# The attention and routing stage of a mixture-of-experts layer in a new order on all engines

### What is the reference?

```python
tau = sigmoid((x[:, -1, :] @ W.T + b) / 10 - 3)          # per batch and feature
h = norm * depthwise_conv(x, powers of tau, length 128)   # (16, 623, 128)
src = layernorm(h)
q, k, v = src @ Wq + bq, src @ Wk + bk, src @ Wv + bv     # 8 heads of 16
qm, km = elu(q) + 1, elu(k) + 1
attn = (qm @ (km.T @ v)) / (qm @ sum(km) + 1e-6)          # linear attention
x1 = ln(src + attn @ Wo + bo, g1, be1)
h = h + ln(x1 + relu(x1 @ W1 + b1) @ W2 + b2, g2, be2)
logits = layernorm(h) @ router_w.T + router_b             # 8 experts
p = softmax(top 2 of logits)
out = h + sum over the two of p * ((silu(h1) * h2) @ fc2.T + b),  h1, h2 = layernorm(h) @ fc1.T + b
```

### What does the change do?

The parts of a step stand in a new order in each engine's queue, and some belong to another step. In TensorE's queue, for example, attention from q on now works on batch i - 2 (before i - 1), the feed-forward part on i - 3 (before i - 2), the transposes of h and of src on i - 1 (before i), and the prefix sums for the slots on i - 5 (before i - 4). The engines' steps are counted apart: VectorE takes the moments of h of batch i in its step i, and TensorE transposes that h in its step i + 1. In the table each entry is a part of a step, with its batch behind it.

| engine | order before | order after |
|---|---|---|
| GpSimd | row numbers and sends (7) i-5, h + be2 i-1, send i-5, power r2 i-3, send i-5, power h i, n2 * g2 i-3, send i-5, power r1 i-1, power h2 i-3 | power r1 i-2, row numbers and sends (6) i-5, one power for r2 i-3 and h i, sends (2) i-5, n2 * g2 i-3, sends (2) i-5, power h2 i-3 |
| TensorE | x i, kv i-1, n1 i-2, n3 i-4, q i-1, km v i-1, logits i-4, num i-1, h i, attn i-1, proj i-1, ffn2 i-2, prefix i-4, src i, ffn2 i-2; ffn1 i-2 in between | n1 i-3, h i-1, q i-2, km v i-2, num i-2, src i-1, attn i-2, proj i-2, prefix i-5, ffn2 i-3, x i, ffn2 i-3, n3 i-4, kv i-1, logits i-4; ffn1 i-3 in between |

VectorE's and ScalarE's queues are ordered anew in the same manner. Besides the order:

- ScalarE's copy of h to hkeep and GpSimd's in-place addition of be2 become one addition by VectorE from PSUM to hkeep, in two instructions (512 and 128 columns).
- The moments of h are taken from PSUM, and no longer from hkeep.
- The variances of r2 and of h lie side by side, and one power of 128 x 10 replaces two of 128 x 5.
- The row numbers are advanced in place in n3x by 4T, for which the constants are set up once; the second sum, into dest, is gone.
- The 48 transposes of the experts' weights, in 12 groups, come after the pipeline and no longer in its last steps. They go through three banks of psB, and ScalarE alone copies them out.

```diff
-        def pipeline(eng, step, drain=None):
+        def pipeline(eng, step):
...
-
-                if drain and B < i < B + 4:
-                    for n in range(4 * (i - B - 1), 4 * (i - B)):
-                        drain(n)
...
+            def inv_std_2h(b):
+
+                new, old = live(b), live(b - 3)
+                if old:
+                    need(pool, s["r2_moments"], b - 2)
+                    need(pool, s["n2_ready"], b - 3)
+                if new:
+                    need(pool, s["h_moments"], b + 1)
+                    need(pool, s["src_ready"], b)
+                lo, hi = 0 if old else NT, 2 * NT if new else NT
+                if lo < hi:
+                    nc.gpsimd.tensor_tensor(rstd_2h[:, lo:hi], mv_2h[:, lo:hi, 1], neg_half[:, lo:hi], ALU.pow).then_inc(s["r2h_rstd"], 1)
...
-                    nc.gpsimd.tensor_tensor(n3x[:, 1 - par, :, :, D + 1].bitcast(i32), dest[:], dest_step[:], ALU.add).then_inc(s["dest_set"], 1)
-                    nc.gpsimd.tensor_tensor(dest[:], dest[:], dest_step[:], ALU.add).then_inc(s["dest_ready"], 1)
...
-                    nc.gpsimd.tensor_tensor(hb, hb, bc(be2_bc), ALU.add).then_inc(s["hb_ready"], 1)
...
+                    to = n3x[:, 1 - par, :, :, D + 1].bitcast(i32)
+                    nc.gpsimd.tensor_tensor(to, to, dest_step[:], ALU.add).then_inc(s["dest_set"], 1)
...
-                    nc.scalar.activation(hkeep[:, bass.ds(b * TP, 512)], psA[:, 0, :], ACT.Copy)
-                    nc.scalar.activation(hkeep[:, bass.ds(b * TP + 512, 128)], psA[:, 1, 0:128], ACT.Copy).then_inc(s["h_kept"], 1)
...
+                    statistics(pair(psA, 0, 1), stats_h).then_inc(s["stats_h_done"], 1)
+                    steady(dve, s["stats_h_done"], b + 1)
+                    moments(mv_h, stats_h).then_inc(s["h_moments"], 1)
...
+                    for t0, n, ps in ((0, 4, psA[:, 0, :]), (4, 1, psA[:, 1, 0:128])):
+                        last = nc.vector.tensor_tensor(hkeep[:, bass.ds(b * TP + t0 * 128, n * 128)].rearrange("p (t n) -> p t n", n=D),
+                                                       ps.rearrange("p (t n) -> p t n", n=D), be2_bc[:].unsqueeze(1).broadcast_to([128, n, D]), ALU.add)
+                    last.then_inc(s["hb_ready"], 1)
...
+            for n in range(12):
+
+                need(pe, s["fc_put"], n - 2)
                 for c in range(4):
                     raw = tile(fc1T, n * 4 + c) if n < 8 else tile(fc2T, (n - 8) * 4 + c)
-                    last = nc.tensor.transpose(psB[:, n % 2, c * 128:(c + 1) * 128], raw, ident[:])
+                    last = nc.tensor.transpose(psB[:, n % 3, c * 128:(c + 1) * 128], raw, ident[:])
                 last.then_inc(s["fc_transposed"], 1)
```

More of the change, by code:

```diff
@@ L405, in step @@
             def step(i, par):
-                cuts = (3, 3, 7) if isinstance(i, int) and i == B + 2 else (7, 8, 9)
-                if isinstance(i, int) and i == 1:
-                    pool.wait_ge(s["weights_loaded"], WEIGHTS)
+                b = i - 2
+                if live(b):
+                    inv_std(b, mv_1, rstd_1, "r1", s["n1_ready"])
                 b = i - 5
@@ L507, in step @@
             def step(i, par):
+                b = i - 2
+                if live(b):
+                    need(act, s["kv_done"], b + 1)
+                    need(act, s["kvacc_done"], b)
+                    nc.scalar.activation(v1[:, 0:4, 0:D], kv4[:, :, D:], ACT.Copy)
+                    nc.scalar.activation(v1[:, 4, 0:D], psB[:, 2, D:2 * D], ACT.Copy).then_inc(s["v_ready"], 1)
+                b = i - 3
+                if live(b):
+                    if isinstance(b, int) and b == 0:
+                        act.wait_ge(s["folded"], 4)
+                    need(act, s["n1_transposed"], b + 1)
+                    need(act, s["ffn2_done"], b)
+                    nc.scalar.activation(x1T[:, 0:512], psC[:, 0, :], ACT.Identity, bias=cols[:, BE1_COL:BE1_COL + 1], scale=cols[:, G1:G1 + 1])
+                    nc.scalar.activation(x1T[:, 512:TP], psC[:, 2, 0:128], ACT.Identity, bias=cols[:, BE1_COL:BE1_COL + 1],
+                                         scale=cols[:, G1:G1 + 1]).then_inc(s["x1T_ready"], 1)
@@ new lines, in step @@
+                b = i - 2
+                if live(b):
+                    if isinstance(b, int) and b == 0:
+                        act.wait_ge(s["folded"], 4)
+                    need(act, s["q_done"], b + 1)
+                    need(act, s["num_done"], b)
+                    nc.scalar.activation(qm[:].rearrange("p (c n) -> p c n", c=2), psB[:, 0:2, 0:HALF], ACT.Exp, bias=cols[:, BQ:BQ + 1]).then_inc(s["q_exp"], 1)
+                    if isinstance(b, int) and b == 0:
+                        act.wait_ge(s["folded"], 4)
+                    need(act, s["q_done"], b + 1)
+                    need(act, s["num_done"], b)
+                    nc.scalar.activation(rq[:].rearrange("p (c n) -> p c n", c=2), psB[:, 0:2, 0:HALF], ACT.Relu, bias=cols[:, BQ:BQ + 1]).then_inc(s["q_act"], 1)
@@ new lines, in step @@
+                b = i - 3
+                if live(b):
+                    hidden(b, 0)
+                    hidden(b, 1)
+                b = i - 4
+                if live(b):
+                    need(act, s["h2_ready"], b)
+                    need(act, s["n2g_ready"], b)
+                    normalise(b, n2, [tile(r2, t) for t in range(NT)], shift_2, rstd_2, "r2", s["n2_ready"])
+                b = i - 3
+                if live(b):
+                    hidden(b, 2)
+                    hidden(b, 3)
+                    hidden(b, 4)
@@ new lines, in step @@
+                b = i - 5
+                if live(b):
+                    need(act, s["n3_ready"], b + 1)
+                    nc.scalar.activation(n3x[:, 1 - par, 1, :, 0:D], n3x[:, 1 - par, 0, :, 0:D], ACT.Copy).then_inc(s["n3_copied"], 1)
+                b = i - 3
+                if live(b):
+                    hidden(b, 5)
+                b = i - 2
+                if live(b):
+                    need(act, s["attn_transposed"], b + 1)
+                    need(act, s["proj_done"], b)
+                    nc.scalar.activation(attnT[:, 0:512], psB[:, 2, :], ACT.Copy)
+                    nc.scalar.activation(attnT[:, 512:TP], psB[:, 1, 0:128], ACT.Copy).then_inc(s["attnT_ready"], 1)
@@ new lines, in step @@
+                b = i
+                if live(b):
+                    if isinstance(b, int) and b == 0:
+                        act.wait_ge(s["setup_dve"], SETUP)
+                        act.wait_ge(s["lift_ready"], 1)
+                    need(act, s["x_transposed"], b + 1)
+                    need(act, s["u_ready"], b)
+                    nc.scalar.activation(xs[:, K:K + 500], psA[:, 0, 0:500], ACT.Copy, scale=norm[:, bass.ds(b, 1)])
+                    nc.scalar.activation(xs[:, K + 500:], psA[:, 1, 0:250], ACT.Copy, scale=norm[:, bass.ds(b, 1)]).then_inc(s["xs_ready"], 1)
@@ new lines, in step @@
+                b = i - 2
+                if live(b):
+                    need(act, s["n1_transposed"], b)
+                    normalise(b, n1, pair(psB, 0, 1, 256), shift_1, rstd_1, "r1", s["n1_ready"])
+                b = i - 4
+                if live(b):
+                    need(act, s["n3_transposed"], b + 1)
+                    need(act, s["logits_done"], b)
+                    nc.scalar.activation(xt[:, 0:512], psA[:, 0, :], ACT.Copy)
+                    nc.scalar.activation(xt[:, 512:TP], psA[:, 1, 0:128], ACT.Copy).then_inc(s["xnT_ready"], 1)
@@ L531, in step @@
                     need(act, s["kvacc_done"], b)
[L532 to L536, removed]
@@ L545, in step @@
[L545 to L554, removed]
@@ L555, in step @@
[L555 to L562, removed]
@@ L633, in evacuate_weights @@
-            def evacuate_weights(n):
-                if n % 2 == 0:
-                    act.wait_ge(s["fc_transposed"], n + 1)
-                    nc.scalar.activation(weights_to(n), psB[:, 0, :], ACT.Copy).then_inc(s["fc_even"], 1)
-            pipeline(act, step, evacuate_weights)
+                    nc.scalar.activation(rk[:, 0:512].rearrange("p (t n) -> p t n", n=D), kv4[:, :, 0:D], ACT.Relu)
+                    nc.scalar.activation(rk[:, 512:], psB[:, 2, 0:D], ACT.Relu).then_inc(s["k_act"], 1)
@@ new lines, in step @@
+                    need(act, s["kv_done"], b + 1)
+                    need(act, s["kvacc_done"], b)
+                    nc.scalar.activation(km[:, 0:512].rearrange("p (t n) -> p t n", n=D), kv4[:, :, 0:D], ACT.Exp)
+                    nc.scalar.activation(km[:, 512:], psB[:, 2, 0:D], ACT.Exp).then_inc(s["k_exp"], 1)
+            pipeline(act, step)
+            for n in range(12):
+                act.wait_ge(s["fc_transposed"], n + 1)
+                nc.scalar.activation(weights_to(n), psB[:, n % 3, :], ACT.Copy).then_inc(s["fc_put"], 1)
@@ new lines, in step @@
+                b = i - 4
+                if live(b):
+                    need(dve, s["n2g_ready"], b + 1)
```

(176 more changed lines are left out.)

321 lines of the change are left out of this document (104 added, 217 removed).

### What does the profiler show before the change?

How to read it: one execution, slowest core, us unless ns; L and a number is a source line. 1 busy time by engine, 2 the same in 40 slices (tenths; PEclk the granted TensorE clock), 3 DMA queues, 4 the chain that set the end, 5 groups by cost and what they waited for, 6 DMA issues and landing times.

```text
span 825.1 us, 17516 instructions
## 1 busy us (share of the span) xinstructions
PE 630.9 (76%) x4777; PEld 576.2 (70%) x4777; DVE 558.9 (68%) x2148; ACT 420.7 (51%) x1014; POOL 520.4 (63%) x572
## 2 busy tenths in 40 slices
PE   2668788888778887888877734399999999999300
PEld 1557587777767777777766533299999999999300
DVE  3355778777787677776766356277777777777365
ACT  1225566667566676567655521155555555555200
POOL 2111035787778877788776777267878777777500
PEclk9979899999999999999999955599999999999755
DMA  4600001111110111110000112323333333332399
GB/s 108 178 19 2 18 20 30 32 41 48 44 38 27 46 47 39 57 37 29 25 22 20 33 32 72 83 76 90 95 94 92 90 90 90 90 95 81 106 366 319
DMA packets 76151, 60.22 MB, mean 73 GB/s; under 512 B 11554, under 2 KB 69684, under 8 KB 76116
## 3 DMA queue, kind: packets, MB, share of 16 engines
q1 hardware_dynamic: 52980, 33.51, 14.9%
q0 software_dynamic: 12416, 21.20, 7.6%
q10 hardware_dynamic: 10720, 5.11, 2.1%
HBM read 32.43 MB, written 27.28 MB: 72 GB/s over the span
## 4 chain that ended last, share of the span: by engine, by line
POOL 37%; issue 19%; DVE 18%; PE 15%; DMA 6%; ACT 3%; SPq 1%; DVEq 1%; POOLq 1%; ACTq 0%
POOL yrows L473 14%; POOL xrows L402 13%; DVE stats L730 4%; DMA fc1T<-yrows 3%; PE psA L1259 3%; PE psB L1259 3%; DVE src L747 3%; PE psC L1270 3%; POOL rstd L390 3%; POOL hkeep L430 2%; POOL rstd_h L390 2%; POOL turns L471 2%; DVE mv L735 2%; DVE stats_h L730 2%; DVE hkeep L875 1%
## 5 line engine op out<-in xcount | busy, mean ns | idle before, releaser
L402 POOL DMA_INDIRECT xrows<-n3x,slot_i x160 | 189.0, 1181 | 49.0 <-issue 47.2
L473 POOL DMA_INDIRECT yrows<-n3x,hidT x164 | 162.6, 991 | 37.8 <-issue 25.8
L660 ACT ACTIVATE n3x<-attn,hidT 128x128 f32<-128x128 f32 x164 | 57.0, 394 | 90.9 <-DVE attn L973 90.9
L990 DVE COPY fc_now<-fc1T 128x512 f32 x164 | 65.4, 440 | 51.5 <-issue 51.4
L390 POOL TENSOR_TENSOR rstd<-mv,neg_half 128x5 f32<-128x5 f32 x48 | 63.4, 1322 | 45.6 <-DVE mv L735 45.2
L1054 PE MATMUL psC<-x1T,w 128*128 128x320 f32 x256 | 88.5, 451 | 0.6 <-ACT x1T L543 0.3
L1259 PE MATMUL psA<-km,fc_now 128*128 128x128 f32 x656 | 88.0, 278 | 0.0
L1259 PE MATMUL psB<-km,fc_now 128*128 128x128 f32 x656 | 87.5, 277 | 0.0
L1270 PE MATMUL psC<-tail,srcT 128*128 128x128 f32 x656 | 86.7, 275 | 0.0
L504 ACT ACTIVATE hidT<-psC,cols 128x320 f32<-128x320 f32 x128 | 64.9, 550 | 40.6 <-PE psC L1054 40.5
L1061 PE MATMUL psC<-w,hidT 128*128 128x128 f32 x640 | 81.9, 275 | 0.0
(11 more groups left out here) (216 smaller groups left out, 1373.6 us busy)
## 6 DMA issues: line engine op xcount, KB each, us to landing
hidT<-xrows SPq DMA_DIRECT2D x164, 65.0 KB
xin<-in_x SPq DMA_DIRECT2D x16, 375.0 KB
hidT<-yrows SPq DMA_DIRECT2D x8, 640.0 KB, 7.8
fc1T<-yrows SPq DMA_DIRECT2D x8, 640.0 KB, 8.6
yrows<-n3x,hidT POOLq DMA_INDIRECT x164
xrows<-n3x,slot_i POOLq DMA_INDIRECT x160, 2.7
out<-src ACTq DMA_DIRECT2D x8, 256.0 KB, 6.9
out<-srcT ACTq DMA_DIRECT2D x8, 256.0 KB, 7.6
```

The source lines that it names most:

```text
L402: pool.indirect_dma_start(xrows[:, :], bass.IndirectOffsetOnAxis(slot_i[0:n, par, k, t:t + 1], 0), n3x[0:n, par, k, t, :], None, compute_o ...
L473: pool.indirect_dma_start(yrows[:, :], bass.IndirectOffsetOnAxis(xj[:, r, v, D + 1:].bitcast(i32), 0), yj[:, r, v, :], None, compute_op=AL ...
L660: last = nc.scalar.activation(yj[:, r, v, :], y_b[:, 1 - q, v, :], ACT.Copy, scale=xj[:, r, v, D:D + 1])
L990: last = nc.vector.tensor_copy(fc1_now[:, q, v, :], fc1T[:, bass.ds(e * (2 * HID), 2 * HID)])
```

### What were the times without the change?

| | before |
|---|---|
| time, median of 3 | 828.49 us |
| profiled execution, time | 827.28 us |
| profiled execution, span | 825.1 us |
| busy: TensorE, VectorE, GpSimd, ScalarE | 76%, 68%, 63%, 51% of the span |
| granted clock of TensorE, mean | 0.916 |
| chain that ended last | GpSimd 37%, issue 19%, VectorE 18%, TensorE 15% |

### What did the forecast say?

The prediction took the queues' orders, waiting for each other, to bound the step, with TensorE's 22.1 us as floor. It summed 828.5 - 24 (some 15 steps) + 5 (late transposes) = 809.5 us, predicting 809, range 789 to 829 us.

### Did it help?

Run time went down by 7.2%.

The changed kernel takes 768.19 us (median of 4, 767.08 to 769.90) against 827.76 us (827.03 to 831.99) of the kernel before on the same chip: the ratio is 0.928, with a 95% interval of 0.924 to 0.932. That is 59.6 us less, where 19 us less was forecast.

What follows compares the result with a forecast made beforehand.

Steps and rivals of the forecast that it cites:

- The direction: Whole kernel: faster, 809 us against 828.5; chance of faster by over 1% 0.66, within 1% 0.20, slower by over 1% 0.14.
- the description of the kernel before: Sixteen-batch stretch: 26.24 us a step, TensorE busy 84.27 of a hundred microseconds, no engine full; queues waiting for each other.
- How much of the 4.1 us a step the new order gives back: Pipeline steps: looser order returns a third to a half of the time above TensorE's floor, about 1.6 us a step.
- The floor that the prediction named: Pipeline steps: TensorE keeps its 22.1 us of work a step, below which the step cannot go.
- That the weight transposes behind the pipeline cost 5 us: End of stage: 48 transposes follow the drain, 13 us at 0.27 us each, partly covered by last sends; 5 us taken back.
- GpSimd's relief of 3.0 us a step: GpSimd's queue: an addition, one power and a small integer sum go, about 3.0 us of 20.9 a step.
- The strongest way to the other side: Attention chain through psB fills about 26 us in any order; period stays, late transposes cost 8 us, 836 us; no own chance.

### Why was the prediction wrong?

The direction was right, and so was the description of the kernel before: no engine was full, and the orders of the queues set the step. Two steps of the working failed, and a third point was weighted wrongly.

- **How much of the 4.1 us a step the new order gives back.** The prediction took a third to a half, 1.6 us a step and 24 us over fifteen steps, and gave no reason for that share. Measured: in the middle of the stage the step fell from 26.2 to 22.5 us, 3.7 us, and from first to last scan, fifteen steps, 48.1 us were saved. The three waits of TensorE (for src 1.45, for the normalised n1 1.58, for v 1.17 us) are all gone, and it is busy for 98.9 of 100 us. Twice the forecast term: this is the term that was mis-sized, by 24 us. The floor that the prediction named, TensorE's own work of 22.1 us a step, was nearly reached. That a new order reaches it was not certain: with GpSimd's power late the same new order gave steps of 27.3 and 29.2 us, and the prediction did not look at the place of that power.
- **That the weight transposes behind the pipeline cost 5 us.** They cost nothing: with them put back into the last steps, the kernel takes 767.1 us against 768.2. They are also shorter than the 13 us that were counted for them. That was 48 times the 0.27 us of one, but they overlap: the row it was taken from has 30 of them in 4.3 us, 0.14 us each. In the kernel after all 48 took 8.3 us. The end of the stage even became 10.8 us shorter, since GpSimd's sends set it; in the changed kernel they follow each other there with gaps of 0.30 us, a batch every 18.8 us and the last in 15.4, and TensorE stands idle for 19.3 us before the experts start. With the new order, the power early, and the old division of work the end takes 119.5 us, and with the old order and the new work 127.4 us against 129.0, so these 10.8 us come from the order for the most part as well.
- **GpSimd's relief of 3.0 us a step**, which the prediction counts up first, is the smaller part. Its size was about right: GpSimd's busy time in a step fell from 20.9 to 17.5 us, though the merged power saved 0.5 us and not 1.2, and the ten sends became shorter by 0.09 us each. The relief alone, in the old order, gives 16.6 us (811.2 us). The new order alone, with every piece of the old work kept, gives 47.8 us (778.9 against 826.7 us on its chip); GpSimd was then full at 23.5 us a step, and relieving it gives the other 11.8 us. The two effects do not add: 16.6 and 47.8 would be 64.4 us, and together they gave 59.6.
- **The strongest way to the other side**, an attention chain of 26 us that no order can shorten, did not exist: that chain runs in steps of 22.5 us, with the same products, exponentials and statistics.

The main cause of the measured 59.6 us is therefore the order of the queues taken together: TensorE has other batches' work where it waited before, and GpSimd makes the power for h, without which src cannot be normalised and transposed, after six of its ten sends. The new order on the other engines does not work without GpSimd's. With the new order on the other engines, the old work and the power where it was in GpSimd's old queue, the kernel took 865.3 us, 37.5 us more than before; the same work with the power moved forward took 778.9 us. And in the changed kernel itself the power moved behind three more sends, with no work added, brought it from 768.2 to 833.7 us. The reverse, GpSimd's early power with the old order elsewhere, was not run; in the kernel before that power already waited 0.72 us for the moments of h. Which of the moves on VectorE's and ScalarE's queues are needed was not tried.

TensorE's clock adds to the loss when the power is late. With the power behind nine sends TensorE waited 3.64 us and was then granted 0.50, the lower of its two levels, from 253.1 to 256.4 us; at work without a break it was back at 1.00 by 257 us. The kernel before, whose waits between 100 and 400 us were at most 2.0 us, kept 1.00 there. The Trainium skill, "TensorE: Matmul & The Clock Gate", Part 1, says that the throttled state of TensorE is the default and that activity releases it; the trace of the run with the late power agrees. The power came 4.1 us later in its round, and the step grew by 4.9 us. That the clock makes the difference is argued and not shown: by an estimate from this stretch, the 3.3 us at 0.50 hold 1.6 us of TensorE's work at 1.00, so there is room for it.

### What carries over to other kernels?

In a software pipeline over in-order queues, add up each engine's own work in a step first: the fullest engine's sum is the floor for any order (here 22.0 us of 26.2; the new order reached 22.5), and each wait of that engine, read from its timeline, names the operation that has to come earlier or the filler that is missing. A short operation on a side engine, behind a row of transfers in the same queue, can set the whole step: look at how many microseconds after the start of its queue's round it comes, and where the operations that need it stand in their queues, not at how busy the engine is. Durations of pipelined products overlap, so a group's cost is its busy time, not the count times the duration of one. When a change combines an order and a division of work, test each with the other undone; their effects need not add.

### What did the runs show of the hardware that was not expected?

- A power on GpSimd took longer when it started together with an operation of VectorE with two inputs in SBUF. With 1.8 us of work added on GpSimd in front of the power (795.0 us) this was so in all five steps from 200 to 320 us, and the power of 128 x 10 took 2.66 to 2.68 us. In the changed kernel VectorE's operation starts 1.17 us after the power; the power takes 1.99 us, and VectorE's operation hardly longer (0.83 and 0.81 us).

```profile
286.50 2.67 POOL L414 TENSOR_TENSOR rstd_2h<-mv_2h,neg_half 128x10 f32<-128x10 f32 x1
286.50 0.81 DVE L882 SCALAR_TENSOR_TENSOR qm<-qm,rq 128x640 f32<-128x640 f32 x1
```

```profile
270.88 1.99 POOL L411 TENSOR_TENSOR rstd_2h<-mv_2h,neg_half 128x10 f32<-128x10 f32 x1 [0.30 <-DVE mv_2h L730]
...
272.05 0.83 DVE L870 SCALAR_TENSOR_TENSOR qm<-qm,rq 128x640 f32<-128x640 f32 x1
```

  The Trainium skill, "SBUF — State Buffer", section "SBUF: two separate sides", says that a VectorE instruction with two SBUF inputs and a GpSimd instruction that reads SBUF contend for a shared pair of ports, and that the one that starts first holds it for its whole length while the other is blocked. The first pair fits (0.68 us more, of the 0.81 us that VectorE's took). The second does not: VectorE's operation was not held, though the power had begun first, and the measurement decides. No run varied this alone.
- One power of 128 x 10 (1.99 us) is cheaper than two of 128 x 5 (2.54 us together with the new order and the old work), by 0.5 us and not by half.
